# An audio-token transformer layer on one core: one written order per engine over the attention rounds and the second normalising, with the V spread moved to ScalarE and the K masking to GpSimd

## The diff under test

Each engine now follows one written list of steps that covers attention, the rest of the first normalising, and all of the second one up to the logits. In the lists, steps of the second normalising, the projection and the residual add of the first quarters stand between attention steps of later tiles. The output turn and projection go tile by tile instead of by pairs. The results take other places in the banks of PSUM (TensorE's output memory), and a helper makes TensorE wait for the last reader of a shared bank. ScalarE spreads all four clips of V and masks nothing; GpSimd masks all four copies of K; VectorE spreads nothing.

```diff
-DRAIN = (0, 1, 2)
 DVE_BIAS = 12
-POOL_HEADS = 3
...
-PE_WITHIN = {1: "d2", 2: "s1", 5: "d3", 6: "s2", 9: "s3"}
-ACT_WITHIN = {-1: "f1", 0: "g1", 3: "f2", 4: "g2", 6: "f3", 7: "g3"}
-DVE_WITHIN = {-2: "e1", -1: "f1 a2", 0: "g1 b2 c2", 1: "h1 s1 d2", 2: "e2 r1 a3", 3: "f2 b3 c3", 4: "g2 d3", 5: "e3 h2 s2", 6: "r2 f3",
-              7: "g3", 8: "h3 s3", 9: "r3"}
-POOL_WITHIN = {-2: "e1", -1: "a2", 0: "c2", 2: "e2 a3", 3: "c3", 5: "e3"}
-AFTER_ATTENTION = """c0 c1 c2 d0 d1 c3 d2 e0 d3 e1 f0 f1 g0 e2 e3 f2 g1 h0 f3 g2 t0 h1 o0 h2 g3 t1 x0 o1 t2 h3 y0 x1 o2
-    t3 y1 x2 o3 y2 y3 x3""".split()
+PE_ORDER = """turn0 qk0 v0 turn1 turn2 qk1 score0 qk2 v1 turn3 qk3 v2 score1 d2 turn4 probs0 score2 mix0 qk4 probs1 turn5 v3 score3 s1 v4 mix1
+    qk5 score4 turn6 probs2 mix2 score5 qk6 probs3 turn7 v5 qk7 d3 turn8 s2 score6 qk8 mix3 probs4 turn9 v6 score7 mix4 probs5 qk9
+    turn10 probs6 mix5 score8 v7 mix6 qk10 probs7 mean0 score9 v8 dev0 probs8 turn11 mix7 qk11 score10 v9 mix8 turn12 probs9 qk12
+    turn13 mean1 v10 score11 probs10 mix9 turn14 qk13 v11 dev1 score12 s3 oturn0 qk14 mix10 v12 probs11 oturn1 score13 mix11 turn15
+    probs12 score14 oturn2 qk15 mix12 oturn3 v13 probs13 out0 mean2 out1 v14 dev2 score15 mix13 out2 oturn4 probs14 out3 v15 out4
+    mix14 oturn5 probs15 oturn6 out5 mix15 oturn7 out6 rturn0 rturn1 rturn2 mean3 out7 rturn3 dev3 oturn8 oturn9 out8 logit0 out9
+    logit1 logit2 logit3 oturn10 oturn11 out10 out11 rturn4 logit4 rturn5 rturn6 logit5 rturn7 logit6 oturn12 logit7 oturn13 out12
+    oturn14 out13 rturn8 oturn15 out14 out15 rturn9 logit8 logit9 rturn10 rturn11 logit10 logit11 rturn12 rturn13 logit12 rturn14
+    logit13 rturn15 logit14 logit15""".split()
+ACT_ORDER = """turn0 qk0 v0 turn1 turn2 qk1 qk2 turn3 v1 qk3 f1 v2 g1 exp0 turn4 probs0 exp1 f2 qk4 v3 exp2 probs1 turn5
+    v4 qk5 probs2 g2 turn6 exp3 exp4 qk6 turn7 v5 qk7 turn8 probs3 qk8 exp5 f3 probs4 turn9 exp6 v6
+    probs5 qk9 g3 probs6 turn10 exp7 v7 qk10 probs7 exp8 v8 turn11 probs8 exp9 qk11 onorm0 turn12 v9 qk12 probs9
+    exp10 oint0 turn13 v10 probs10 qk13 turn14 exp11 v11 oturn0 qk14 onorm1 probs11 oturn1 exp12 v12 turn15
+    probs12 exp13 oturn2 qk15 oint1 oturn3 v13 probs13 exp14 v14 onorm2 oturn4 probs14 exp15 v15 oturn5 probs15 oint2 oturn6
+    oturn7 rturn0 rturn1 rturn2 rturn3 oturn8 oturn9 onorm3 oturn10 oturn11 rturn4 oint3 rturn5 rturn6 rturn7 oturn12 oturn13 oturn14
+    oturn15 rturn8 rturn9 rturn10 rturn11 rturn12 rturn13 rturn14 rturn15""".split()
+DVE_ORDER = """a2 e1 a3 f1 b2 c2 g1 scale0 d2 h1 scale1 e2 s1 b3 f2 scale2 attend0 c3 r1 scale3 g2 attend1 scale4 d3 attend2 s2
+    scale5 h2 e3 r2 f3 scale6 attend3 omean0 g3 attend4 scale7 s3 attend5 h3 scale8 attend6 odev0 scale9 ovar0 ofac0
+    attend7 omean1 scale10 attend8 oabs0 odev1 scale11 attend9 oround0 ovar1 r3 scale12 ofac1 attend10 scale13 oabs1
+    attend11 omean2 scale14 attend12 add0 odev2 add1 oround1 ovar2 scale15 ofac2 add2 attend13 add3 xmean0 add4 oabs2
+    attend14 add5 xnorm0 attend15 omean3 add6 odev3 oround2 ovar3 add7 xmean1 ofac3 add8 add9 xnorm1 oabs3 add10 add11 xmean2 oround3
+    xnorm2 add12 add13 add14 add15 xmean3 xnorm3""".split()
+POOL_ORDER = """mask0 e1 a2 mask1 mask2 a3 mask3 c2 centre0 e2 centre1 centre2 mask4 c3 centre3 mask5 centre4 mask6 e3 centre5 mask7 centre6 mask8
+    mask9 centre7 centre8 mask10 oroot0 centre9 mask11 centre10 mask12 oint0 centre11 mask13 oroot1 centre12 mask14 centre13 oint1
+    mask15 centre14 oroot2 centre15 xroot0 oint2 oroot3 xroot1 oint3 xroot2 xroot3""".split()
 
 
 def follow(order, steps):
 
     for step in order:
-        if step[0] in steps:
-            steps[step[0]](int(step[1:]))
-
-
-
-PE_ROUND = "project_qk+1 turn+2 turn_probs-2 within score+0 project_v+0 mix-2"
-ACT_ROUND = "take_qk+1 take_probs-2 exps-1 mask_act+1 spread_v+0 turned+2 within"
-DVE_ROUND = "attend-3 within scale+0 spread_v+0"
-POOL_ROUND = "centre-1 mask_pool+1 within"
-
-
-LEADS = range(-3, 3)
-
-
-def rounds(order, steps, within={}, within_steps={}):
-
-    order = [w.replace("+", " ").replace("-", " -").split() for w in order.split()]
-    for n in range(-max(LEADS), TILES - min(LEADS)):
-        for name, *lead in order:
-            if name == "within":
-                follow(within.get(n, "").split(), within_steps)
-            elif 0 <= n + int(lead[0]) < TILES:
-                steps[name](n + int(lead[0]), (n + int(lead[0])) % AB)
+        name = step.rstrip("0123456789")
+        if name in steps:
+            steps[name](int(step[len(name):]))
+
+
+def tile_steps(**steps):
+
+    return {name: (lambda t, f=f: f(t, t % AB)) for name, f in steps.items()}
 
...
-        psT2 = [PS[i][:, :].rearrange("p (t k n) -> p t k n", t=2, k=KC) for i in (0, 1)]
-        psO = [PS[7][:, 0:D], PS[2][:, 0:D]]
-        psM = [PS[3 + q][:, 0:QT] for q in range(TILES // QT)]
-        psL = PS[3]
+        HALF = TILES // 2
+        psO = [PS[5][:, 256:256 + D]] * HALF + [PS[1][:, 0:D], PS[3][:, 0:D]] * (HALF // 2)
+        psX = [psT] * HALF + [PS[2][:, 0:KC * P].rearrange("p (k n) -> p k n", k=KC)] * HALF
+        psMean = PS[7][:, 276:276 + QT]
+        psDev = PS[7][:, 280:280 + QT]
+        psL = PS[6][:, 256:256 + TILES * E]
...
+            reader = {}
+
+            def bank(name, *released):
+
+                if reader.get(name):
+                    pe.wait_ge(*reader[name])
+                reader[name] = released
...
             def mix(t, u):
                 pe.wait_ge(s_pT, t + 1)
                 pe.wait_ge(s_v_spread, t + 1)
-                pe.wait_ge(s_v_spread_act, t + 1)
-                free(pe, s_attended, t)
+                bank("mixed", s_attended, t + 1)
...
+            def out_mean(q):
+                pe.wait_ge(s_o_means, q + 1)
+                bank("mixed", s_o_mean_read, q + 1)
+                mm(psMean, const(C_MEAN, P), SM[:, 0, QT * q:QT * (q + 1)], start=True, stop=True).then_inc(s_o_mean, 1)
+
+            def out_dev(q):
+                pe.wait_ge(s_o_squares, q + 1)
+                bank("mixed", s_var["batch2"], q + 1)
+                mm(psDev, const(C_MEAN, P), SM[:, 1, QT * q:QT * (q + 1)], start=True, stop=True).then_inc(s_o_square_mean, 1)
+
+            def turn_out(t):
+                pe.wait_ge(s_o_quantised, t // QT + 1)
+                bank("turned", s_oT, t + 1)
+                turn(t, psT).then_inc(s_o_turned, 1)
+
+            def project_out(t):
+                pe.wait_ge(s_oT, t + 1)
+                if t < HALF:
+                    bank("scores", s_h_new, t + 1)
+                else:
                     free(pe, s_h_new, t - 1)
-                    for k in range(KC):
-                        last = mm(psO[t % 2], XQT[:, t // 2 % 2, t % 2, k, :], TO[:, k, :], start=k == 0, stop=k == KC - 1)
-                    last.then_inc(s_o_made, 1)
-
-
-            def turn_rows(pair):
-                pe.wait_ge(*copied[pair % 2])
-                for t in range(2):
-                    for k in range(KC):
-                        last = nc.tensor.transpose(psT2[pair % 2][:, t, k, :], X[:, 2 * pair + t, k * P:(k + 1) * P], const(C_IDENT, P))
+                    pe.wait_ge(s_qk_taken, TILES)
+                    pe.wait_ge(s_v_spread, TILES)
+                for k in range(KC):
+                    last = mm(psO[t], XQT[:, t % QT, k, :], TO[:, k, :], start=k == 0, stop=k == KC - 1)
+                last.then_inc(s_o_made, 1)
+
+            def turn_rows(t):
+                pe.wait_ge(s_normed["row2"], t // QT + 1)
+                if t < HALF:
+                    bank("turned", s_x2T, t + 1)
+                else:
+                    free(pe, s_x2T, t)
+                    pe.wait_ge(s_pT, TILES)
+                for k in range(KC):
+                    last = nc.tensor.transpose(psX[t][:, k, :], X[:, t, k * P:(k + 1) * P], const(C_IDENT, P))
                 last.then_inc(s_x2_turned, 1)
-                copied[pair % 2] = s_x2T, pair + 1
-
-            def logits(q):
+
+            def logits(t):
                 pe.wait_ge(s_misc_in, 48)
-                pe.wait_ge(s_normed["row2"], q + 1)
-                turn_rows(2 * q)
-                turn_rows(2 * q + 1)
-                for t in tiles_of(q):
-                    pe.wait_ge(s_x2T, t // 2 + 1)
-                    for k in range(KC):
-                        last = mm(psL[:, t * E:(t + 1) * E], XT[:, t // 2 % 2, t % 2, k, :], GW[:, k, :], start=k == 0, stop=k == KC - 1)
-                    last.then_inc(s_logits_made, 1)
-
-            follow(AFTER_ATTENTION, {"c": lambda q: batch_mean(psM, q), "d": lambda q: batch_mean(psM, q, 1), "t": project_out, "y": logits})
+                pe.wait_ge(s_x2T, t + 1)
+                bank("scores")
+                for k in range(KC):
+                    last = mm(psL[:, t * E:(t + 1) * E], XT[:, t % QT, k, :], GW[:, k, :], start=k == 0, stop=k == KC - 1)
+                last.then_inc(s_logits_made, 1)
+
```

(169 more changed lines are left out.)

43 lines of the change are left out of this document (9 added, 34 removed).

## What the kernel has to compute

```python
def _bitlinear(x, w):
    mu = jnp.mean(x, axis=(1, 2), keepdims=True)      # over a whole clip
    var = jnp.var(x, axis=(1, 2), keepdims=True)
    x_norm = (x - mu) * jax.lax.rsqrt(var + EPS)
    return _act_quant(x_norm) @ _weight_quant(w).T    # int8 rows, ternary weights

h = _L0_tok_ref(x, L0_tok_W, L0_tok_b, L0_tok_gamma, L0_tok_beta)
# attention: q, k, v and the output projection are each a _bitlinear, with a softmax between
h = h + _L0_attn_ref(_layernorm(h, axis=-1), L0_attn_w_q, L0_attn_w_k, L0_attn_w_v, L0_attn_w_o)
# experts: gate logits, top 2 of 8, relu(x @ w1 + b1) @ w2 + b2, weighted
h = h + _L0_ffn_ref(_layernorm(h, axis=-1), ...)
```

## Where the time went without the edit

| what | value |
|---|---|
| median of 3 runs | 526.18 us (526.08 to 528.83) |
| profiled execution | 526.26 us, span 524.4 us |
| PE busy | 423.3 us (81%) |
| DVE busy | 252.1 us (48%) |
| ACT busy | 182.0 us (35%) |
| POOL busy | 227.8 us (43%) |

### One profiled run, no edit

One profiled execution on the slowest core, in us unless ns is written; L12 is line 12 of the kernel. 1 busy time (PEld: TensorE's weight loads), 2 busy tenths in 40 slices (PEclk: granted clock), 3 DMA queues, 4 the chain that ended last, 5 costly groups with the idle time before them and its releaser, 6 DMA issues.

```text
span 524.4 us, 12211 instructions
## 1 busy us (share of the span) xinstructions
PE 423.3 (81%) x4064; PEld 382.1 (73%) x4065; DVE 252.1 (48%) x668; ACT 182.0 (35%) x525; POOL 227.8 (43%) x267
## 2 busy tenths in 40 slices
PE   5995386889723585049999999999999999999991
PEld 4884275777611374038999999999999999999990
DVE  1898969876968864963133222332223322233210
ACT  0013547788344231000523333233332333323330
POOL 1134544566233110364344555545555545555522
PEclk9998558899955575569999999999999999999997
DMA  8559600000190219701111212121211222211210
GB/s 310 172 181 413 253 3 2 4 4 4 30 293 0 80 62 237 253 1 30 22 32 32 40 27 34 34 40 32 40 24 31 39 36 39 31 31 33 32 18 0
DMA packets 25181, 39.08 MB, mean 75 GB/s; under 512 B 3228, under 2 KB 19228, under 8 KB 24892
## 3 DMA queue, kind: packets, MB, share of 16 engines
q1 hardware_dynamic: 18044, 29.85, 16.9%
q0 software_dynamic: 7104, 8.79, 10.1%
HBM read 30.63 MB, written 8.91 MB: 75 GB/s over the span
## 4 chain that ended last, share of the span: by engine, by line
PE 68%; DVE 18%; ACT 4%; POOL 4%; issue 3%; DMA 1%; ACTq 0%; SPq 0%; DVEq 0%; POOLq 0%
PE PS L633 25%; PE PS L641 24%; PE PS L429 5%; DVE ST L910 3%; PE PS L538 2%; PE PS L587 2%; PE PS L622 2%; PE PS L611 1%; DVE SM L944 1%; PE PS L527 1%; POOL SM L826 1%; POOL X L849 1%; PE PS L486 1%; PE PS L516 1%; DVE H L1004 1%
## 5 line engine op out<-in xcount | busy, mean ns | idle before, releaser
L633 PEld LDWEIGHTS PS<-XGT,H 128*128 128x128 f32 x1184 | 137.8, 192 | 3.4 <-issue 1.6
L633 PE MATMUL PS<-XGT,H 128*128 128x128 f32 x1184 | 138.3, 275 | 1.2 <-ACT XGT L762 1.2
L867 POOL DMA_INDIRECT out<-Y,SIDX x37 | 88.0, 2377 | 103.7 <-issue 82.8
L1228 DVE TENSOR_TENSOR Y<-PS,B 128x256 f32<-128x256 f32 x37 | 15.7, 424 | 161.8 <-PE PS L641 161.8
L762 ACT ACTIVATE XGT<-PS 128x256 f32<-128x256 f32 x37 | 14.2, 384 | 190.5 <-PE PS L622 190.5
L641 PE MATMUL PS<-W,HT 128*128 x304 | 68.8, 379 | 0.0
L641 PE MATMUL PS<-W,QI 128*128 x288 | 65.1, 379 | 0.0
L1236 DVE COPY H<-W 128x2048 f32 x37 | 45.4, 1228 | 36.4 <-PE PS L633 33.6
L641 PEld LDWEIGHTS PS<-W,HT 128*128 128x128 f32 x304 | 56.4, 190 | 6.9
L641 PEld LDWEIGHTS PS<-W,QI 128*128 128x128 f32 x288 | 53.3, 190 | 6.5
L826 POOL TENSOR_TENSOR SM<-SM,CO 128x4 f32<-128x4 f32 x20 | 21.5, 1078 | 75.0 <-DVE SM L917 75.0
(11 more groups left out here) (162 smaller groups left out, 522.9 us busy)
## 6 DMA issues: line engine op xcount, KB each, us to landing
W<-in_w SPq DMA_DIRECT2D x16, 1024.0 KB, 11.3
W<-in_xp SPq DMA_DIRECT2D x16, 320.0 KB, 2.9
normed_rows<-X SPq DMA_DIRECT2D x4, 512.0 KB, 2.9
out<-H SPq DMA_DIRECT2D x4, 480.0 KB, 7.7
W<-in_attn_w SPq DMA_DIRECT2D x1, 1024.0 KB, 8.9
B<-in_b SPq DMA_DIRECT2D x1, 1024.0 KB, 19.8
W<-in_wt SPq DMA_DIRECT2D x1, 640.0 KB, 3.9
XG<-normed_rows,SIDX POOLq DMA_INDIRECT x37, 2.8
```

Of the source, the lines that this page charges most:

```text
L633: last = mm(psH[u][half][:, h, :], WB[:, u, k, c:c + P], XGT[:, u, k, :], start=k == 0, stop=k == KC - 1)
L867: pool.indirect_dma_start(out_rows, bass.IndirectOffsetOnAxis(ap=SIDX[:, 1, u:u + 1], axis=0), Y[:, u, :], None, bounds_check=B * NP - 1, ...
```

## On the chip

New time over old: 0.9648, so faster.

The changed kernel takes 507.62 us (median of 4 runs, 506.89 to 508.41) against 526.13 us for the kernel before: a ratio of 0.9648, 95% interval 0.9597 to 0.9698, or 18.5 us less. The profiled execution has a span of 506.6 us against 524.4.

What follows compares the result with a forecast made beforehand. Attention was bounded by nearly full VectorE and ScalarE, the stage behind it by one quarter's chain. Attention +12 us and stage -30 gave -18; with 2 us taken off for unfit orders, 510 us, range 499 to 520.

Steps and rivals of the forecast that it cites:

- 2 us for lists that do not fit: Written engine orders: 2 us taken off the forecast gain of 18 us, for orders that do not fit.
- The stage is a chain and can be hidden: Attention to logits: 61.8 us, busiest engine 41.8; hiding the first quarters' work behind attention leaves about 32 us.
- 18 us to the quantising of the last quarter: Behind attention: quantising the last quarter alone, with some work of other quarters between, instead of 27.7 us for four.
- 14 us from there to the logits: Behind the last quantising: adds, moments, normalising and logits of the last quarter, 14 us instead of 34.1.
- Attention pays about 12 us: Attention: filled with later work, it ends about 12 us later, near 153 us.
- 63 and 61 us of work at 85 to 90 per cent of use: Attention: VectorE's and ScalarE's load after the moves, with waits in written order, carrying the whole stretch.
- load shifted between engines (8.9 us off VectorE): Attention: VectorE loses the V spread, 8.9 us; ScalarE loses the mask, 5.5, and gains half the spread, 10.9.
- The danger named: Attention: full engines in fixed order stall at shared banks, over 30 us longer, kernel about 531 us; slower chance 0.09.
- Routing and experts unchanged: Routing and experts: forecast to stay unchanged by the change.

## Looking back

### Why the prediction was right, and where its reasons were off

The forecast was 510 us, from a sum of 12 us more of attention, 30 us less of the stage behind it, and 2 us for lists that do not fit; measured were 507.62 us.

The main cause of the outcome: the second normalising of two quarters and most of a third, and the projection and add of the first six tiles, now run inside attention. The stage behind attention fell from 61.0 to 33.4 us, attention ended 10.2 us later, and everything after the logits kept its length (321.6 against 321.9 us). With all those steps put back behind attention and nothing else undone, the stage took 72.0 us and the kernel 534.08 us, over the 527.59 us of the kernel before beside it; with only the normalising left inside attention, the stage took 54.8 us and the kernel 529.15 us; with the overlap kept and the division of V and K undone, the stage stayed at 33.2 us.

Point by point:

- **The stage is a chain and can be hidden: right.** It was forecast at about 32 us and measured 33.4, 27.6 us less instead of 30. Its division into two parts rested on a misreading. The prediction took 168.4 us for the time at which the last quarter was quantised in the kernel before (27.7 us for four quarters, 34.1 us from there to the logits). That rounding is the third quarter's; the last one ends at 177.3 us, which makes 35.9 and 25.1 us, counted from the end of attention at 141.4 us. From its parts the prediction put 18 us to the quantising of the last quarter and 14 us from there to the logits; measured were 15.6 and 17.8 us. So the total came out near by two misses that offset each other, and in that it was lucky. On the chain of the second part stand 2.9 us of turns and logits of earlier quarters, which TensorE does ahead of and between the last quarter's projections, and 5.9 us of turns and logits of the last quarter at a granted clock of 0.50.
- **Attention pays about 12 us: right in size (10.2 us), its reason only half borne out.** The reason given was that VectorE and ScalarE become full, with 63 and 61 us of work at 85 to 90 per cent of use. They worked 60.3 and 57.2 of 71.7 us, 84 and 80 per cent. Less moved than forecast: VectorE's work in the stage behind fell by 19.0 us (41.1 to 22.1) and not by 23, ScalarE's by 8.5 (20.3 to 11.8) and not by 11; and some of VectorE's work went ahead of it, where it was busy 19.2 of 20 us between 60 and 80 us instead of 14.9. With the old division of V and K from the fifth tile on, VectorE worked 67.1 of 79.3 us and attention ended 7.7 us later, which fits the reason. But with the six early adds and their turns put behind attention VectorE worked 4.3 us less and attention ended at the same time, with VectorE half idle in its last rounds and TensorE's clock granted at 0.68 instead of 1.00 there, which made the last steps 2.6 us longer. So the total load alone does not set its end. Nor do ScalarE's two longest waits for factors: with these two steps placed later it ended 1.3 us earlier. How the rest of the 10 us divides between load, waits and clock was not settled.
- **The new division of V and K stood in the sum only as load shifted between engines (8.9 us off VectorE); it carries about half of the gain.** With the old division from the fifth tile on, the kernel took 516.96 us beside 526.73 us of the kernel before: the overlap gives 1.8% there, about half of the 3.5%, and attention pays 17.9 us for it (159.3 less 141.4) instead of 10.2. The new division without the overlap made the kernel 1.2% slower than the one before, but not through attention, which ended 2.6 us earlier: the stage behind it, in the tile-by-tile form with its banks and lists, was 11.0 us longer.
- **The 2 us for lists that do not fit cannot be told apart in the measured times.** The spans give 27.6 less of the stage, 10.2 more of attention and 0.3 less behind the logits, 17.8 us together (18.5 by the medians). The lists, with the form and the banks that go with them, cost far more where nothing overlaps: with overlap and division both undone, the kernel was 3.5% slower than the one before.
- **The danger named, attention stretched by over 30 us through waits at shared banks, did not come.** The largest stretch in any of these kernels was 25.2 us (166.6 less 141.4), in one whose steps for V held up the start as well.
- **Routing and experts unchanged: right,** 321.5 to 321.9 us in every kernel.

### What to carry to other kernels

When a stage is a chain between half-idle engines (here 61.0 us with at most 41.1 us of work on any of them), put its early parts beside the stage ahead, and price both sides: the chain of the last part that stays, and the longer stage ahead. How far along the chain the early parts go matters: with only the normalising moved ahead the kernel took 529.15 us beside 527.59 us of the kernel before, and the gain came with the first six projections and adds. Relieving the busiest engine of the stage ahead lowers what it pays: 10.2 us here, against 17.9 us with the old division of V and K on twelve of sixteen tiles. A form that saves banks, such as one tile at a time through one bank, can serve for work that runs beside other work and cost when it stands alone: the stage took 72.0 us with it, in its lists and without overlap, and 61.0 us with the paired form.

### What the runs showed of the hardware

Two very small VectorE steps on the chain of the second normalising took six times their usual length beside GpSimd. In the timeline of VectorE in the kernel after, the multiply of four elements per partition at line 912, once during attention and once behind the work of GpSimd:

```profile
124.59 0.98 DVE L912 TENSOR_TENSOR SM<-SM 128x4 f32<-128x4 f32 x1
...
149.22 0.16 DVE L912 TENSOR_TENSOR SM<-SM 128x4 f32<-128x4 f32 x1
```

In the timeline of GpSimd of the same kernel:

```profile
124.56 1.00 POOL L796 TENSOR_TENSOR W<-W 128x480 f32<-128x480 f32 x1 [0.27 <-DVE W L1042]
...
148.08 0.93 POOL L810 TENSOR_SCALAR X<-X,SM 128x256 f32<-128x256 f32 x2 [1.16 <-DVE SM L929]
```

The multiply at 124.59 us ends as the subtraction of GpSimd (line 796) ends, at 125.6 us, and takes 0.98 us; at 149.22 us, with GpSimd idle, it takes 0.16. The same pair meets at 140.85 us (0.99 us). The Trainium skill says in SBUF — State Buffer, section "Who interferes with whom", that a VectorE instruction with two inputs in SBUF contends with a GpSimd instruction that reads SBUF. This trace agrees, with 0.98 against 0.16 us.

GpSimd's power step on four elements per partition took 1.05 us on average, as long as its subtraction on 480 (1.00 us), so a small inverse root on the chain costs it about a microsecond.
